# Another start-up order for a linear-attention and sign-FFN layer: one tile per group over eight PSUM banks

## The diff under test

The leading tiles get all eight banks: tile t has banks 2t and 2t + 1 in each of the four groups. Slices are followed by two tiles (v, y) or one (k, q), and the other tiles are projected whole afterwards. Tile 4 carries the attention of tile 0 alone, tiles 5 to 7 carry two each, and tile t carries that of t - 1 from tile 8 on. On VectorE and ScalarE, key and query factors are made for each tile instead of each pair, and the statistics of tile 5 move ahead of the keys. The zeroing of Spad moves from VectorE to GpSimd; `outt` has six slots instead of five, and a slot of Wf is asked for again after the comparison instead of after the sign. Wb is asked for behind the first slice of Wf, the bias on the SyncE queue, Wo once qT of tile 0 has landed, Wv without a wait for x. The diff, cut:

```diff
-OS = 5
+OS = 6
...
     if t < LEAD:
         return []
-    if t < LEAD + 3:
-        return [2 * (t - LEAD), 2 * (t - LEAD) + 1]
+    if t == LEAD:
+        return [0]
+    if t < LEAD + 4:
+        u = t - LEAD - 1
+        return [2 * u + 1, 2 * u + 2]
     return [t - 1]
...
+    def first(kind, name, t):
+        for j in range(2):
+            add((kind, t, j), 2 * t + j, name, 2 * t + j + 1)
...
-        def group(kind, W, t0):
+        def slices(kind, W, tiles, there=None):
 
             for di in range(NT):
-                weight_there(kind, t0, di)
-                for t in (t0, t0 + 1):
+                if there is not None:
+                    there(di)
+                for t in tiles:
                     for j in range(2):
...
+        def value_slice(di):
+            if di >= 4 and di - 2 < LEAD:
+                turn_x(di - 2)
+            pe.wait_ge(wv_landed[di], 16)
+
+        def ffn_slice(di):
+            pe.wait_ge(sign_done, di + 1)
...
         pe.wait_ge(ident_done, 1)
-        for t in range(LEAD):
-            turn_x(t)
-        group("v", Wv, 0)
-        group("v", Wv, 2)
-        group("y", Wf, 0)
+        turn_x(0)
+        turn_x(1)
+        slices("v", Wv, (0, 1), value_slice)
+        for t in range(2, LEAD):
+            xnT_ready(t)
+            project("v", Wv, t, 0)
+            project("v", Wv, t, 1)
+        slices("y", Wf, (0, 1), ffn_slice)
         first_betas()
-        group("y", Wf, 2)
-        group("k", Wk, 0)
-        group("k", Wk, 2)
-        group("q", Wq, 0)
-        group("q", Wq, 2)
-        for t in range(LEAD, LEAD + 3):
+        for t in range(2, LEAD):
+            project("y", Wf, t, 0)
+            project("y", Wf, t, 1)
+        slices("k", Wk, (0,), key_slice)
+        for t in range(1, LEAD):
+            project("k", Wk, t, 0)
+            project("k", Wk, t, 1)
+        slices("q", Wq, (0,), query_slice)
+        for t in range(1, LEAD):
+            project("q", Wq, t, 0)
+            project("q", Wq, t, 1)
+        t = LEAD
+        beta_logits(t)
+        project("k", Wk, t, 0)
+        project("k", Wk, t, 1)
+        project("q", Wq, t, 0)
+        project("q", Wq, t, 1)
+        scores(0, 0)
+        project("v", Wv, t, 0)
+        project("v", Wv, t, 1)
+        context(0, 0)
+        scores(0, 1)
+        project("y", Wf, t, 0)
+        project("y", Wf, t, 1)
+        context(0, 1)
+        mix(0)
+        for t in range(LEAD + 1, LEAD + 4):
...
         act.wait_ge(const_done, 1)
+        act.activation(lnv[:, 3:4], eps[:, :], AF.Ln)
...
-        v.memset(Spad[:, :], 0.0)
...
         for i in range(NT):
             sign(i)
+        stats(LEAD)
+        shift(LEAD)
...
-        stats(LEAD)
-        shift(LEAD)
+        stats(LEAD + 1)
+        shift(LEAD + 1)
         for t in range(2, LEAD):
             ffn(t, 0)
             ffn(t, 1)
-        clip(2)
-        clip(3)
+            clip(t)
         n = 0
-        for t in range(0, LEAD, 2):
-            for u in (t, t + 1):
-                head_sums(ssk, u, n, 0)
-                head_sums(ssk, u, n + 1, 1)
-                n += 2
-            guard(ssk, t, n - 2, guard_k)
-            guard(ssk, t + 1, n, guard_k)
+        for t in range(LEAD):
+            head_sums(ssk, t, n, 0)
+            head_sums(ssk, t, n + 1, 1)
+            n += 2
+            guard(ssk, t, n, guard_k)
             key_factor(t)
-            key_factor(t + 1)
             keys(t)
-            keys(t + 1)
...
-        stats(LEAD + 1)
+        t = LEAD
+        logits(t)
+        head_sums(ssk, t, n, 0)
+        head_sums(ssk, t, n + 1, 1)
+        guard(ssk, t, n + 2, guard_k)
         v.wait_ge(frees["qh_done"], 2 * LEAD)
         v.memset(pS[:, :], 0.0).then_inc(state_zero, 1)
-        shift(LEAD + 1)
-        for t in range(LEAD, LEAD + 3):
+        key_factor(t)
+        keys(t)
+        head_sums(ssq, t, n + 2, 0)
+        head_sums(ssq, t, n + 3, 1)
+        n += 4
+        guard(ssq, t, n, guard_q)
+        mask_scores(0, 0)
+        queries(t)
+        stats(t + 2)
+        shift(t + 2)
+        mask_scores(0, 1)
+        ffn(t, 0)
+        ffn(t, 1)
+        clip(t)
+        mix(0)
+        for t in range(LEAD + 1, LEAD + 4):
...
-        pool.wait_ge(x_landed[0], 16)
+        pool.memset(Spad[:, :], 0.0).then_inc(spad_zero, 1)
...
             if i >= OS:
-                pool.wait_ge(sign_done, i - OS + 1)
+                pool.wait_ge(compared, i - OS + 1)
             pool.dma_start(slot(outt, i, OS), wfT_hbm[i * 128:(i + 1) * 128, :]).then_inc(wf_landed[i], 16)
-        pool.dma_start(bias[:, :], fbi_hbm.broadcast_to([128, D])).then_inc(bias_landed, 16)
-        pool.dma_start(Wb[:, :].rearrange("p (a c) -> p a c", c=H),
-                       wb_hbm.rearrange("(a p) c -> p a c", p=128)).then_inc(wb_landed, 16)
+            if i == 0:
+                pool.dma_start(Wb[:, :].rearrange("p (a c) -> p a c", c=H),
+                               wb_hbm.rearrange("(a p) c -> p a c", p=128)).then_inc(wb_landed, 16)
...
-        pool.wait_ge(kT_landed[3], 16)
+        pool.wait_ge(qT_landed[0], 16)
         for i in range(NT):
-            if i == 4:
-                pool.wait_ge(qT_landed[1], 16)
...
-        sp.wait_ge(sign_done, NT)
+        sp.wait_ge(wv_landed[NT - 1], 16)
         load(LEAD)
+        sp.dma_start(bias[:, :], fbi_hbm.broadcast_to([128, D])).then_inc(bias_landed, 16)
         load(LEAD + 1)
         turn_x(LEAD)
         for t in range(LEAD):
             turn_k(t)
         turn_q(0)
-        turn_q(1)
         turn_x(LEAD + 1)
-        turn_q(2)
-        turn_q(3)
+        for t in range(1, LEAD):
+            turn_q(t)
```

More of the change, by code:

```diff
@@ L51, in add @@
         last[bank] = (name, count)
-    def group(kind, name, t0, b0):
-        for t in (t0, t0 + 1):
-            for j in range(2):
-                add((kind, t, j), b0 + 2 * (t - t0) + j, name, 2 * t + j + 1)
+    def first(kind, name, t):
+        for j in range(2):
+            add((kind, t, j), 2 * t + j, name, 2 * t + j + 1)
     rot = [0]
@@ L66, in pair @@
             turn((kind, t, j), name, 2 * t + j + 1)
+    add(("x", 0), 4, "x_turned", 1)
+    add(("x", 1), 5, "x_turned", 2)
+    add(("x", 2), 6, "x_turned", 3)
+    add(("x", 3), 7, "x_turned", 4)
     for t in range(LEAD):
[L69 to L72, removed]
+        first("v", "v_ev", t)
+    for t in range(2):
+        first("y", "y_ev", t)
     add(("b", 0), 7, "z_done", 1)
[L74 to L78, removed]
+    for t in range(2, LEAD):
+        first("y", "y_ev", t)
+    for t in range(LEAD):
+        first("k", "kh_done", t)
+    for t in range(LEAD):
+        first("q", "qh_done", t)
     for t in range(LEAD, ntl):
@@ L199, in build_program @@
     doubled = new_sem("doubled")
+    spad_zero = new_sem("spad_zero")
     compared = new_sem("compared")
@@ L276, in group, with key_slice, query_slice @@
                             ins.then_inc(bank_full, 1)
+        def value_slice(di):
[4 more added lines that the diff above has]
+            pe.wait_ge(sign_done, di + 1)
+        def key_slice(di):
+            pe.wait_ge(wk_landed[di], 16)
+        def query_slice(di):
+            pe.wait_ge(wq_landed[di], 16)
         def first_betas():
@@ L373, in pe_program @@
         pe.wait_ge(ident_done, 1)
-        for t in range(LEAD):
-            turn_x(t)
-        group("v", Wv, 0)
-        group("v", Wv, 2)
-        group("y", Wf, 0)
-        first_betas()
-        group("y", Wf, 2)
-        group("k", Wk, 0)
-        group("k", Wk, 2)
-        group("q", Wq, 0)
-        group("q", Wq, 2)
-        for t in range(LEAD, LEAD + 3):
+        turn_x(0)
[6 more added lines that the diff above has]
+        slices("y", Wf, (0, 1), ffn_slice)
+        first_betas()
+        for t in range(2, LEAD):
+            project("y", Wf, t, 0)
[24 more added lines that the diff above has]
+        for t in range(LEAD + 1, LEAD + 4):
             a, b = attended(t, NTL)
@@ L405, in pe_program @@
             mix(b)
-        for t in range(LEAD + 3, NTL):
+        for t in range(LEAD + 4, NTL):
             beta_logits(t)
@@ L498, in spad_evac @@
             act.wait_ge(state_full, t - t // CH + 1)
+            if t == 0:
+                act.wait_ge(spad_zero, 1)
             for par in range(2):
@@ L509, in act_program @@
         xnT_evac(0)
+        xnT_evac(1)
         rstd_of(2)
-        xnT_evac(1)
         rstd_of(3)
@@ L517, in act_program @@
             v_evac(t, 1)
-        beta_of(0, 0, LEAD * H)
         rstd_of(LEAD)
         normalise(LEAD)
-        n = 0
-        for t in range(0, LEAD, 2):
-            for u in (t, t + 1):
-                square(("k", u, 0), n)
-                square(("k", u, 1), n + 1)
-                n += 2
[L527 to L535, removed]
+        beta_of(0, 0, LEAD * H)
         rstd_of(LEAD + 1)
         normalise(LEAD + 1)
-        for t in range(LEAD, LEAD + 3):
+        n = 0
+        for t in range(LEAD):
+            square(("k", t, 0), n)
```

(69 more changed lines are left out.)

## The computation

```python
xn = _layernorm(x, axis=-1)
q = (xn @ Wq).reshape(B, L, H, Dh)          # H = 16, Dh = 64, L = 2048, D = 1024
k = (xn @ Wk).reshape(B, L, H, Dh)
v = (xn @ Wv).reshape(B, L, H, Dh)
beta = jax.nn.sigmoid(xn @ Wb + bb)
q = _l2norm(q)
k = _l2norm(k)
scores = einsum('blhd,bthd->bhlt', q, k) * beta * tril(ones)   # no softmax
attn = einsum('bhlt,bthe->blhe', scores, v).reshape(B, L, D) @ Wo
w = (weights >= 0.0) * 2.0 - 1.0
ffn = clip(einsum('bsi,oi->bso', xn, w) * scale + bias, -100, 100)
return x + attn + ffn
```

## Where the time went without the edit

| | |
|---|---|
| time, median of 3 runs | 690.36 us (689.96 to 693.89) |
| profiled execution: its time, span of the slowest core | 688.19 us, 686.6 us |
| spans of the cores | 675.6 to 686.6 us |
| PE busy | 646.4 us (94%) |
| DVE busy | 434.2 us (63%) |
| ACT busy | 279.4 us (41%) |
| POOL busy | 51.1 us (7%) |
| HBM read, written | 55.12 MB, 16.78 MB |

### One profiled run, no edit

One profiled execution on the slowest core, in us unless ns is written; L12 is line 12 of the kernel. 1 busy time (PEld: TensorE's weight loads), 2 busy tenths in 40 slices (PEclk: granted clock), 3 DMA queues, 4 the chain that ended last, 5 costly groups with the idle time before them and its releaser, 6 DMA issues.

```text
span 686.6 us, 14138 instructions; the slowest of 8 cores (675.6 to 686.6 us)
## 1 busy us (share of the span) xinstructions
PE 646.4 (94%) x4832; PEld 312.4 (46%) x4832; DVE 434.2 (63%) x757; ACT 279.4 (41%) x628; POOL 51.1 (7%) x79
## 2 busy tenths in 40 slices
PE   2959966999999999999999999999999999999997
PEld 1424423444444444445444444444444444444443
DVE  6264874466567666666667666667666676666564
ACT  3202343244344444434444444444454434445431
POOL 4060010100000000000000000000000000000000
PEclk9989988999999999999999999999999999999999
DMA  8999999747676455755555656554655666444634
GB/s 193 242 200 177 111 129 164 148 102 149 123 138 122 106 130 123 132 123 116 111 111 119 138 124 131 103 128 117 109 122 124 139 123 110 113 103 94 108 78 108
DMA packets 118277, 88.26 MB, mean 129 GB/s; under 512 B 100544, under 2 KB 100544, under 8 KB 118208
## 3 DMA queue, kind: packets, MB, share of 16 engines
q1 hardware_dynamic: 106656, 57.70, 38.6%
q0 software_dynamic: 11552, 29.66, 25.5%
HBM read 55.12 MB, written 16.78 MB: 105 GB/s over the span
## 4 chain that ended last, share of the span: by engine, by line
PE 85%; DMA 8%; POOL 2%; SPq 2%; DVE 1%; ACT 1%; issue 1%; DVEq 0%; ACTq 0%; POOLq 0%
PE pB L299 56%; PE pB L311 16%; DMA Wk<-wk 3%; PE pCx L351 3%; DMA outt<-wfT 3%; PE pSc L330 3%; PE pCx L358 2%; SPq L868 2%; DMA xf<-x 1%; PE pB L272 1%; PE pS L368 1%; PE pSc L272 1%; PE pB L291 1%; POOL Wv L820 1%; POOL Wk L831 1%
## 5 line engine op out<-in xcount | busy, mean ns | idle before, releaser
L311 PE MATMUL pB<-Wo,ctxT 128*128 128x512 bf16 x512 | 116.8, 382 | 2.9 <-ACT ctxT L493 2.9
L472 ACT ACTIVATE sq<-pB 128x512 f32<-128x512 f32 x120 | 71.5, 598 | 102.4 <-PE pB L299 92.6
L299 PE MATMUL pB<-Wq,xnT 128*128 128x512 bf16 x448 | 104.2, 387 | 0.0
L299 PE MATMUL pB<-Wv,xnT 128*128 128x512 bf16 x448 | 101.5, 380 | 0.0
L299 PE MATMUL pB<-Wk,xnT 128*128 128x512 bf16 x448 | 101.5, 380 | 0.0
L299 PE MATMUL pB<-Wf,xnT 128*128 128x512 bf16 x448 | 101.5, 379 | 0.0
L621 DVE TENSOR_REDUCE ssk<-sq 128x8 f32<-128x512 f32 x64 | 43.4, 685 | 69.5 <-ACT sq L472 69.5
L663 DVE TENSOR_TENSOR sT<-pSc,mask 128x1024 bf16<-128x1024 f32 x64 | 78.1, 1220 | 2.2 <-PE pSc L330 2.2
L311 PEld LDWEIGHTS pB<-Wo,ctxT 128*128 128x128 bf16 x512 | 49.8, 98 | 63.3 <-issue 5.1
L688 DVE TENSOR_TENSOR outt<-outt,pB 128x512 f32<-128x512 f32 x64 | 44.0, 688 | 50.0 <-PE pB L311 49.8
L839 POOL DMA_DIRECT2D outt<-x x31 | 26.3, 848 | 550.4 <-DVE outt L688 550.4
(11 more groups left out here) (113 smaller groups left out, 619.5 us busy)
## 6 DMA issues: line engine op xcount, KB each, us to landing
xf<-x SPq DMA_DIRECT2D x32, 512.0 KB, 4.1
outt<-x POOLq DMA_DIRECT2D x31, 512.0 KB, 5.5
out<-outt SPq DMA_DIRECT2D x31, 512.0 KB, 2.7
outt<-wfT POOLq DMA_DIRECT2D x8, 512.0 KB, 18.3
Wv<-wv POOLq DMA_DIRECT2D x8, 256.0 KB, 10.3
Wk<-wk POOLq DMA_DIRECT2D x8, 256.0 KB, 19.2
Wq<-wq POOLq DMA_DIRECT2D x8, 256.0 KB, 28.5
Wo<-wo POOLq DMA_DIRECT2D x8, 256.0 KB, 8.2
```

Source lines behind the costliest of these rows:

```text
L299: ins = pe.matmul(b, slot(xnT, t, XTS, di * 128, di * 128 + 128), W[:, di * D + j * 512:di * D + j * 512 + 512], start=(di == 0), stop=(di ...
L311: ins = pe.matmul(b, slot(ctxT, t, CS, p * 128, p * 128 + 128), Wo[:, p * D + j * 512:p * D + j * 512 + 512], start=(p == 0), stop=(p == P ...
L472: act.activation(sq[:, (n % 2) * 512:(n % 2 + 1) * 512], bank(key), AF.Square).then_inc(sq_done, 1)
```

## On the chip

Faster: a run takes 0.53% less time than it did.

The changed kernel takes 689.43 us (median of 20 runs) against 693.86 us before: ratio 0.9947, 95% interval 0.9924 to 0.9970. That is some 3.7 us faster by the ratio, where 16 were forecast, and 689 us lies outside the range. (The ratio leaves out executions in the chip's slower state, three of the changed kernel's 20, at 734 to 796 us with the cores of one die or the other at a lower clock.) The profiled execution took 688.05 us, its slowest core spans 686.4 us.

A forecast was written before the change was run, and what follows sets the result against it. TensorE was taken as the bound from about 135 us, so only start-up losses could be saved: 17.8 + 5 - 5 - 2 = about 16 us, giving 674 us, range 664 to 685.

The forecast's parts named there:

- the two attention waits: TensorE's waits for masked scores (6.8 us) and turned queries (5.3 us); of 12.1 us some 5 us were to stay.
- my sum: Start-up savings: 17.8 us idle plus 5 for clock, minus 5 attention waiting, minus 2 slice waiting, about 16 us.
- idle time from 40 to 60 us: TensorE busy only 14.38 us in this stretch, one of three stretches with 17.8 us idle counted in the sum.
- the wait for Wb: TensorE's 4.6 us start-up wait should vanish, with Wb asked for right after Wf's first slice instead of behind the bias.
- about 2: In the start-up, about 2 us of waiting for weight slices was expected to stay.
- the lower clock: Granted clock 0.83 to 0.86 from 40 to 60 and 80 to 120 us; about 5 us more counted as saving.
- The way to the other side: VectorE pays the ScalarE trip per tile: four extra, 6 us; 696 us if it sets the pace; slower 0.06.
- the stretch from 80 to 100 us: TensorE busy 14.69 us there, one of three stretches whose 17.8 us of idle time the sum counted.

## Looking back

### Why the prediction was wrong

The direction was right and the size was not: 16 us were forecast, about 3.7 were measured (0.9947 of the time, 0.9924 to 0.9970).

**Main cause: tile 4's wait for the masked scores stayed, 6.9 us after against 6.8 before (means of the cores 4.6 and 5.8).** I had held that tile 5's statistics, moved ahead of the keys, would free the load of tile 6, and had left 5 us of 12.1 for the two attention waits together (masked scores and turned queries). Tile 5's turning (its transpose by DMA) did come earlier, at 86.6 us instead of 96.7. The step failed at the queue. The load of tile 6 still stands on the SyncE queue behind the turnings of q, and the last two of these landed with Wo: that of tile 2 was asked for at 92 us and landed at 109.0 us, just after Wo's last slice at 108.6, and the issue of tile 3's took 9.9 us. So the load was asked for at 105.7 us (108.6 before), VectorE got to the statistics of tile 6 at 111.6 us, and the second mask, next in its order, came at 114.1 us. With nothing changed but the loads of tiles 6 and 7 put ahead of the turning of q, the wait vanished, tile 5 began 6.3 us earlier and the ratio went from 0.9947 to 0.9837, about 7.6 us. That is more than half of the shortfall of 12; one transfer in the wrong place in a queue hid it. By the terms of my sum the step misses by 4.8 us, since the sum had let 5 us of waiting stand: 6.9 us for the mask stayed, and a new wait of 2.9 us for tile 4's keys came in, 9.8 us together.

**The lead did not get shorter.** I counted TensorE's 5.6 us of idle time from 40 to 60 us as gain, because the wait for Wb would vanish and Wf, Wk and Wq would be asked for earlier. The Wb wait (4.6 us) did vanish. But the same change moved the bias and two tiles of x to the time when Wf lands: Wf's last slice came at 51.6 us instead of 40.9, TensorE idled 6.8 us in that stretch, where I had left about 2, and Wk was asked for at 37.7 us, no earlier than before. Tile 4 began at 87.4 us in the profiled execution, against 84.8 (means of the cores). The failed step was to take a wait for one transfer as a term of its own. From 20 to 80 us the transfers are busy at a share of 1.01 to 1.15, and in the orders tried, what landed earlier made something else land later. With the bias and x behind Wf, Wf's last slice came back by about half of its delay, the bias was late (54.7 us instead of 42.3) and tile 4 began at 88.6 us; with x behind Wf and the bias right behind it, Wk's slices were waited for (4.1 us) and tile 4 began at 90.9 us, on another chip. With half of Wk and Wq left out of that last order it began at 84.3 us: there the bytes bind. With the bias late, leaving out the same half moved it by only 1.0 us (87.6 against 88.6), and in the changed kernel's own order it was not tried, so what holds Wf there besides the three transfers stays open.

**The clock.** I had taken 5 us for the lower clock and got little of it: the granted clock is 0.83 and 0.84 in the stretches from 40 to 60 and 100 to 120 us, as before (0.83, 0.84), and TensorE still stood still in both, 6.8 and 8.6 us. From 80 to 100 us it rose from 0.86 to 1.00, but from 20 to 40 us it fell from 1.00 to 0.91.

**The way to the other side came true in part.** Making key and query factors tile by tile was to cost up to 6 us if VectorE set the pace. The trip through ScalarE, between the head sums and the queries, takes 1.0 us for a tile, where it took 1.5 us for a pair, so eight trips instead of four cost about 2 us more (an estimate from these two). VectorE finished tile 3's queries 5.9 us behind TensorE's last query matmul of the lead (89.7 and 95.6 us), against 6.4 us before (86.2 and 92.6 us). But behind these queries TensorE now waits 2.9 us for VectorE's keys of tile 4, a wait that the kernel before does not have; what part of it the trips make was not isolated. And VectorE becomes the next limit: where the lead was made to end 6.6 us earlier, only 2.9 us were left at tile 5.

**What went as forecast:** the waits for Wb (4.6 us) and for the turned queries (5.3 us) are gone, and the stretch from 80 to 100 us has 2.8 us more of TensorE. What part of the change brought the 0.5% was not isolated.

### What to carry to other kernels

Idle time of the bounding engine in a start-up is a gain only if what ends it really moves: follow each wait back through every queue to the transfer at its head, and ask what stands ahead of that one in the new order. When the transfers are busy all the time, count the bytes ahead of the first use beside the waits. A load that an in-order engine will stop for belongs ahead of transfers that wait on others, even when it isn't needed for the next tile.

### What the runs showed of the hardware

In the changed kernel the turnings by DMA on the SyncE queue landed with or behind plain transfers that had been asked for on the GpSimd queue earlier or at about the same time: xnT of tile 4, asked for at 57 us, landed at 77.7 us with the last slice of Wq (77.7 us, asked for at 46 us), and qT of tile 2, asked for at 92.2 us among Wo's slices (89.1 to 92.7 us), landed at 109.0 us behind the last of them (108.6 us). A turning with little else in flight took 3.3 us (qT of tile 0). The issue grew too, 9.9 us for qT of tile 3 against 1.2 us for that of tile 0, and the load of tile 6 behind it was asked for only when that had ended, at 105.7 us.

Runs with fewer bytes agree, each on one core. With half of Wk and Wq left out, x behind Wf and the bias right behind it, Wq's last slice landed at 64.8 us and the turning of xnT at 65.6 us. With the same half left out and the bias late, Wq's last slice had landed (58.6 us) before this turning was asked for (59.5 us), and it took 3.1 us. The order is not strict: with the loads of tiles 6 and 7 moved ahead, tile 2's turning was asked for within 0.2 us of Wo's first slice on four cores, and landed at 96 to 98 us on three of them and at 108.5 us on the fourth. No run here shows whether the queues or the memory order them so.
